# Ten of sixteen groups of normalized rows transposed by crossbar DMA, and the last row tile stored in two halves

**Profiler page.** The page is one execution under the profiler, slowest core; times in us unless marked ns, Lnnn a source line. Parts: engine busy times, 40 slices in busy tenths (PEclk is TensorE's granted clock), DMA queues, the critical chain, the costliest instruction groups (busy, mean ns, idle before and its releaser), DMA issues.

```text
span 2539.8 us, 44023 instructions; the slowest of 8 cores (2527.9 to 2539.8 us)
## 1 busy us (share of the span) xinstructions
PE 2513.7 (99%) x15531; PEld 1490.1 (59%) x15531; DVE 1582.4 (62%) x2492; ACT 959.3 (38%) x2173; POOL 428.5 (17%) x327
## 2 busy tenths in 40 slices
PE   7999999999999999999999999999999999999999
PEld 3544444544444888888888887444444444444444
DVE  4665777678688555555555556766665656666663
ACT  3667666555444556556555564000000000000000
POOL 0011110001120464121121110111111111111110
PEclk9999999999999999999999999999999999999999
DMA  9566674334343522332232233344555554544452
GB/s 262 188 197 197 225 216 147 133 118 138 111 137 121 142 101 100 115 120 101 101 117 103 115 109 105 116 153 154 158 171 171 170 167 161 162 154 154 154 154 102
DMA packets 104375, 369.33 MB, mean 145 GB/s; under 512 B 11440, under 2 KB 27840, under 8 KB 90592
## 3 DMA queue, kind: packets, MB, share of 16 engines
q1 hardware_dynamic: 64448, 227.99, 26.4%
q0 software_dynamic: 21280, 73.50, 9.9%
q10 hardware_dynamic: 18432, 65.02, 8.2%
HBM read 251.09 MB, written 117.47 MB: 145 GB/s over the span
## 4 chain that ended last, share of the span: by engine, by line
PE 97%; DVE 1%; DMA 1%; issue 0%; ACTq 0%; ACT 0%; DVEq 0%
PE ps L1430 30%; PE ps L1346 29%; PE ps L1238 18%; PE ps L1225 9%; PE ps L1438 7%; PE ps L1336 2%; PE ps L1205 1%; PE ps L1244 1%; DMA w2s<-wkt 1%; PE ps L1402 0%; ACTq L1071 0%; PE ps L1251 0%; DVE r L882 0%; ACT xnt L1066 0%; DVE w2s L880 0%
## 5 line engine op out<-in xcount | busy, mean ns | idle before, releaser
L1346 PE MATMUL ps<-xnt,w1s 128*128 128x256 bf16 (+1 forms) x3840 | 478.2, 273 | 0.1
L1238 PE MATMUL ps<-xnt,r 128*128 128x512 bf16 (+3 forms) x2304 | 470.2, 363 | 0.0
L842 DVE COPY ps<-ps 128x512 f32<-128x512 f32 x360 | 251.8, 700 | 338.8 <-PE ps L1346 334.6
L1158 ACT ACTIVATE r<-ps,b1l 128x256 f16<-128x256 f32 x944 | 370.7, 482 | 208.0 <-DVE ps L846 208.0
L1346 PEld LDWEIGHTS ps<-xnt,w1s 128*128 128x128 fp8e4 x3840 | 375.7, 98 | 44.0 <-issue 0.3
L1176 ACT ACTIVATE ps<-ps 128x512 f32<-128x512 f32 x96 | 55.9, 583 | 905.0 <-PE ps L1438 841.7
L1346 PE MATMUL ps<-xnt,w2s 128*128 128x256 f16 (+1 forms) x2880 | 373.2, 273 | 0.5 <-DVE ps L842 0.5
L1238 PEld LDWEIGHTS ps<-xnt,r 128*128 128x128 bf16 x2304 | 218.7, 98 | 226.5 <-issue 6.6
L1346 PEld LDWEIGHTS ps<-xnt,w2s 128*128 128x128 fp8e4 x2880 | 281.7, 98 | 33.6 <-issue 1.0
L698 DVE TENSOR_REDUCE r<-ps 128x1 f32<-128x512 f32 (+3 forms) x288 | 184.9, 645 | 142.5 <-PE ps L1238 132.9
L1043 ACT ACTIVATE ps<-ps,r 128x512 f32<-128x512 f32 (+3 forms) x288 | 180.5, 627 | 165.9 <-DVE r L698 165.2
(11 more groups left out here) (150 smaller groups left out, 2767.5 us busy)
## 6 DMA issues: line engine op xcount, KB each, us to landing
hs<-r SPq DMA_DIRECT2D x60, 1024.0 KB, 5.2
r<-x SPq DMA_DIRECT2D x93, 512.0 KB, 5.5
xnt<-xs SPq DMA_DIRECT2D x30, 1024.0 KB, 6.4
w1s<-hs ACTq DMA_DIRECT2D x60, 512.0 KB, 9.4
r<-hs ACTq DMA_DIRECT2D x60, 512.0 KB, 8.0
w2s<-x SPq DMA_DIRECT2D x35, 512.0 KB, 4.8
w2s<-w1t POOLq DMA_DIRECT2D x32, 512.0 KB, 6.2
xs<-xnt SPq DMA_DIRECT2D x16, 1024.0 KB, 4.6
```

The lines of the kernel that those rows point to most:

```text
L842: v.tensor_copy(bank(fbank(R, dst)), bank(fbank(R, src))).then_inc(v_k, 1)
L1158: a.activation(h6(hc(i, u // 2))[:, :, g, t % 4, h], w, AF.Gelu, bias=b1l[:, t + 16 * g:t + 16 * g + 1]).then_inc(a_g, 1)
L1238: m = t.matmul(b, qt[:, o:o + 128], xnt[:, c * 4096 + j * 512:c * 4096 + j * 512 + w], start=j == 0, stop=j == NJ - 1)
L1346: k = t.matmul(bank(fbank(R, which))[:, q * 256:(q + 1) * 256], w[:, j, f * 128:(f + 1) * 128], x[:, j, :], start=fresh and q == 0 and j = ...
```

**Starting point.**

- median time: 2534.85 us (2532.91 to 2535.54, 3 runs)
- span of the profiled execution, slowest core (core 7): 2539.8 us
- spans of the 8 cores in it: 2527.9 to 2539.8 us
- TensorE matmul (PE) busy: 2513.7 us, 99%
- VectorE (DVE) busy: 1582.4 us, 62%
- ScalarE (ACT) busy: 959.3 us, 38%
- GpSimd (POOL) busy: 428.5 us, 17%
- share of PE in the chain that ended last: 97%
- granted TensorE clock, core 7: 0.995 of full speed
- traffic with HBM: 251.09 MB read, 117.47 MB written

**Computes.**

```python
def _layernorm(x, axis=-1, eps=1e-5):
    m = jnp.mean(x, axis=axis, keepdims=True)
    v = jnp.var(x, axis=axis, keepdims=True)
    return (x - m) / jnp.sqrt(v + eps)

def _L0_attn_ref(X, Wq, bq, Wk, bk, Wv, bv):
    Q = X @ Wq + bq
    K = X @ Wk + bk
    V = X @ Wv + bv
    S_ = jnp.einsum('bqd,bkd->bqk', Q, K)
    S_ = jnp.tril(S_) / dk                      # dk = sqrt(1024)
    A = jax.nn.softmax(S_, axis=2)
    return jnp.einsum('bqk,bql->bql', A, V)     # = rowsum(A) * V

def _L0_ffn_ref(x, W1, b1, W2, b2):             # _ternary: -1, 0, 1 by a threshold from mean |W|
    h = jnp.einsum('bsd,fd->bsf', x, _ternary(W1)) + b1
    h = jax.nn.gelu(h, approximate=False)
    return jnp.einsum('bsf,df->bsd', h, _ternary(W2)) + b2

xn = _layernorm(x, axis=-1)                     # x: (16, 4096, 1024) f32
x = x + _L0_attn_ref(xn, ...) + _L0_ffn_ref(xn, ...)
```

**Modification.** For the groups in `XBAR` (5 to 9 and 11 to 15) the sync engine issues four transposing DMAs, one for each row tile, from `xnb` to the slot of `xnt`. They wait for the normalization, and from group 8 on for the store of the slot's earlier contents and for the scores that read them. TensorE's transposes and ScalarE's copies of these groups are gone; whoever waited for them waits for the DMAs' semaphores, one for even and one for odd groups. Groups 0 to 4 and 10 go as before. In the third stage the row tile that is finished last is stored in two halves of its columns: the right one when its part is there, the left one behind the store of its neighbour.

```diff
@@ -23,6 +23,7 @@
 NZ = 10
 RING = (6, 7, 0, 1, 2, 3)
 FIRST = (4, 5, 2, 3)
+XBAR = (5, 6, 7, 8, 9, 11, 12, 13, 14, 15)
 
 
 class Steps:
@@ -190,6 +191,7 @@
     d_xo = [sem(f"d_xo{i}") for i in range(4)]
     d_out = [sem(f"d_out{i}") for i in range(4)]
     d_rs = sem("d_rs")
+    d_t = [sem("d_t0"), sem("d_t1")]
     d_rr = [sem(f"d_rr{i}") for i in range(2)]
     d_w2d = sem("d_w2d")
     d_w2q = sem("d_w2q")
@@ -315,21 +317,29 @@
     trans_at, dot_at = {}, {}
     for m in range(2, NG):
         for i in range(4):
+            if m not in XBAR:
+                k = (0, 1, 1, 2)[i] if m % G == 2 else i
+                trans_at.setdefault((m - 2, k), []).append(4 * m + i)
             if m == G:
-                trans_at.setdefault((G - 1, 4 + i), []).append(4 * m + i)
                 dot_at[G - 2, 2 * i] = 4 * m + i
             elif m == G + 1:
-                trans_at.setdefault((G - 1, 18 + i), []).append(4 * m + i)
                 dot_at[G - 1, 20 + 2 * i] = 4 * m + i
             elif m % G == 2:
-
-                trans_at.setdefault((m - 2, (0, 1, 1, 2)[i]), []).append(4 * m + i)
                 dot_at[m - 2, i] = 4 * m + i
             else:
-                trans_at.setdefault((m - 2, i), []).append(4 * m + i)
                 dot_at[m - 2, 2 * i] = 4 * m + i
 
 
+
+    onpe = [q for q in range(NT) if q // 4 not in XBAR]
+
+    def turned(q):
+
+        return sum(p <= q for p in onpe)
+
+    def crossed(n):
+
+        return 64 * sum(m <= n and m % 2 == n % 2 for m in XBAR)
 
     A_TILES = ([(dt, 0, dt) for dt in range(4)] + [(dt, 1, (5, 6, 7, 4)[dt]) for dt in range(4)] +
                [(4 + dt, 0, dt) for dt in range(4)] + [(4 + dt, 1, (6, 7, 0, 1)[dt]) for dt in range(4)])
@@ -457,8 +467,22 @@
 
         def keep(n):
 
-            sp.wait_ge(a_xt, 4 * n + 4)
+            if n in XBAR:
+                sp.wait_ge(d_t[n % 2], crossed(n))
+            else:
+                sp.wait_ge(a_xt, turned(4 * n + 3))
             sp.dma_start(xs_h.ap()[n * 128:(n + 1) * 128, :], xnt[:, (n % G) * 4096:(n % G + 1) * 4096]).then_inc(d_xs, 16)
+
+        def cross(n):
+
+            if n >= G:
+                sp.wait_ge(d_xs, 16 * (n - G + 1))
+                sp.wait_ge(pe_s, tb(G - 1) + 4 * (n - G) + 4)
+            slot = xnt[:, (n % G) * 4096:(n % G + 1) * 4096].rearrange("p (j c) -> p j c", j=NJ)
+            for i in range(4):
+                sp.wait_ge(v_xn, 4 * n + i + 1)
+                sp.dma_start_transpose(slot[:, :, i * 128:(i + 1) * 128], xnb[:, i * 1024:(i + 1) * 1024]
+                                       ).then_inc(d_t[n % 2], 16)
 
         for o in range(8):
             sp.dma_start(wqf[:, o * 1024:o * 1024 + 512], wqt_h.ap()[o * 128:(o + 1) * 128, 0:512]).then_inc(d_wq[o], 16)
@@ -476,6 +500,8 @@
         keep(1)
         load_x(3)
         for n in range(NG):
+            if n + 2 in XBAR:
+                cross(n + 2)
             if n + 2 < NG:
                 keep(n + 2)
             if n == G - 1:
@@ -491,7 +517,7 @@
                          rrt[32 * b:32 * b + 32, :].rearrange("i (c j) -> i c j", c=2)).then_inc(d_rs, 16)
 
         sp.wait_ge(d_w2d, 16 * NFT)
-        sp.wait_ge(pe_t, NT)
+        sp.wait_ge(pe_t, len(onpe))
         sp.wait_ge(v_dot, NT)
         sp.wait_ge(v_w, 64)
         sp.wait_ge(pe_s, tb(NG))
@@ -556,6 +582,11 @@
 
                 sp.wait_ge(v_xv, 6 * (P + 1 - 1))
                 load_xv(k // 4 + 1)
+            if k == NT - 2:
+
+                sp.wait_ge(v_o, taken(P, "B"))
+                sp.dma_start(out_h.ap()[q * 128:(q + 1) * 128, 512:1024], xo[k % 4][:, 512:1024]).then_inc(d_out[k % 4], 16)
+                continue
             if k < 2:
 
                 sp.wait_ge(v_b0, k + 1)
@@ -569,8 +600,11 @@
             if k % 2 == 1 and 2 <= P and P + 2 < 2 * NG:
                 sp.wait_ge(v_xv, 6 * (P - 1))
                 load_rr(P + 2)
+        q = row_tile(NT - 2)
+        sp.wait_ge(v_o, taken(NT // 2 - 1, "D"))
+        sp.dma_start(out_h.ap()[q * 128:(q + 1) * 128, 0:512], xo[(NT - 2) % 4][:, 0:512]).then_inc(d_out[(NT - 2) % 4], 16)
         for s in range(4):
-            sp.wait_ge(d_out[s], 16 * ((NT - 1 - s) // 4 + 1))
+            sp.wait_ge(d_out[s], 16 * ((NT - 1 - s) // 4 + 1 + (s == (NT - 2) % 4)))
 
 
     def pool_prog(gp):
@@ -611,7 +645,7 @@
                     gp.wait_ge(v_w, i + 1)
                     gp.dma_start(w2d_h.ap()[(i - 32) * 128:(i - 31) * 128, :], w_dst(i)).then_inc(d_w2d, 16)
         gp.wait_ge(v_w, 64)
-        gp.wait_ge(pe_t, NT)
+        gp.wait_ge(pe_t, len(onpe))
         gp.wait_ge(v_dot, NT)
 
         gp.wait_ge(v_df, 8)
@@ -673,7 +707,10 @@
             v.wait_ge(a_rs, q // 4 + 1)
             if q >= 4:
 
-                v.wait_ge(pe_t, q - 3)
+                if q // 4 - 1 in XBAR:
+                    v.wait_ge(d_t[(q // 4 - 1) % 2], crossed(q // 4 - 1))
+                else:
+                    v.wait_ge(pe_t, turned(q - 4))
                 v.wait_ge(v_dot, q - 3)
             v.tensor_scalar(xnb[:, i * 1024:(i + 1) * 1024], x_tile(q), mv[:, 2 * i:2 * i + 1], rstd[:, i:i + 1],
                             ALU.subtract, ALU.mult).then_inc(v_xn, 1)
@@ -1062,8 +1099,8 @@
 
                 a.wait_ge(v_wk, 16)
             slot = xnt[:, (n % G) * 4096:(n % G + 1) * 4096].rearrange("p (j c) -> p j c", j=NJ)
-            a.wait_ge(pe_t, q + 1)
-            a.activation(slot[:, :, i * 128:(i + 1) * 128], bank16(4 + q % 2).rearrange("p (j c) -> p j c", j=NJ), AF.Copy
+            a.wait_ge(pe_t, turned(q))
+            a.activation(slot[:, :, i * 128:(i + 1) * 128], bank16(4 + turned(q) % 2).rearrange("p (j c) -> p j c", j=NJ), AF.Copy
                          ).then_inc(a_xt, 1)
 
 
@@ -1199,10 +1236,10 @@
     def tensor_prog(t):
         def transpose(q):
             t.wait_ge(v_xn, q + 1)
-            if q >= 2:
-                t.wait_ge(a_xt, q - 1)
+            if turned(q) > 2:
+                t.wait_ge(a_xt, turned(q) - 2)
             for j in range(NJ):
-                k = t.transpose(bank16(4 + q % 2)[:, j * 128:(j + 1) * 128],
+                k = t.transpose(bank16(4 + turned(q) % 2)[:, j * 128:(j + 1) * 128],
                                 xnb[:, q % 4 * 1024 + j * 128:q % 4 * 1024 + (j + 1) * 128], ident[:])
             k.then_inc(pe_t, 1)
 
@@ -1219,7 +1256,10 @@
         def query(n, e):
             slot = (n % G) * 4096
             b = bank(ring("q", n, e))
-            t.wait_ge(a_xt, 4 * n + 4)
+            if n in XBAR:
+                t.wait_ge(d_t[n % 2], crossed(n))
+            else:
+                t.wait_ge(a_xt, turned(4 * n + 3))
             bank_free("q", n, e)
             for j in range(NJ):
                 k = t.matmul(b, aw[:, j * 1024 + e * 128:j * 1024 + (e + 1) * 128],
@@ -1325,7 +1365,6 @@
 
 
         t.wait_ge(v_w, 32)
-        t.wait_ge(a_xt, NT)
         for m in range(NFT):
             f = m // 2 + 16 * (m % 2)
             if m == 2:
```

**Predicted.** TensorE was taken as the bound, busy 2513.7 of 2539.8 us with 97% of the chain of waits. Sum: 2534.85 - 17.7 (transposes) - 1 (end) + 1.5 (small waits) = 2517.7, about 2518 us; range 2513 to 2531.

**Effect.** New time over old: 0.9925, so faster.

The changed kernel takes 2515.57 us (median of 4 runs, 2514.74 to 2516.8), against 2534.11 us before in the same session (2532.91 to 2535.54): the ratio is 0.9925, with a 95% interval of 0.991 to 0.994, or 18.5 us less. In later runs the cores of one die at times had a far lower clock (down to 0.82); all times and ratios here leave those runs out.

The account below looks back on a forecast made before the run.

Parts of the forecast that it names:

- Each row tile takes 0.44 us of TensorE, 40 of them 17.7 us, all on the path: First stage, between scores: taking 40 of 64 transposed row tiles off TensorE, 0.44 us each, saves 17.7 us.
- ScalarE's copies count for nothing: First stage: ScalarE's 40 copies of transposed tiles go too, but ScalarE has slack, so no gain is counted.
- Only half of one store waits for the last sum, which gives 1 us: Kernel end: half of one store waits for VectorE's last sum, instead of two 512 KB stores; 1 us off, an estimate.
- 1 to 2 us for small waits for the crossbar: First stage: allowance for small added waits for the transposing DMAs, entered in the sum as 1.5 us.
- Four transfers land within 13 us at group 11: Group 11, the tightest place: four 256 KB DMAs have 13 us; plain 512 KB ones land in about 5 us.
- Groups 5 to 8 and 12 to 15 have more scores before them and so more time: First stage: these groups' transposing DMAs have more time to land than group 11's, about 13 us; no separate cost.
- The way to a slower kernel: Transposing DMAs several times below plain rate, 20 us or more per group; TensorE and VectorE stand, near 2550 us; slower 0.10.

**Why the prediction was right.**

The forecast was 2518 us, 17 us below, and 2515.6 us was measured. The main cause of the gain is the one it named: 40 row tiles' worth of transposes left TensorE, which is the engine that sets the time. With the transposing DMAs (the crossbar) kept and those transposes run as idle work on TensorE, the kernel took 2532.5 us instead of 2515.6: set against the kernel before, 16.2 of the 18.5 us were gone. One step, that the groups 5 to 8 have time to spare, missed, and two terms of the sum were mis-sized.

- *Each row tile takes 0.44 us of TensorE, 40 of them 17.7 us, all on the path.* Held: on core 3 the query products of group 8 come 8.9 us earlier after 20 tiles, once the start is set off (from the first query product at 55.88 us to 414.22 before, from 54.12 to 403.52 after: 358.34 and 349.40 us), and 8.9 / 20 is 0.447 us each, 17.9 us for 40. (40 x 0.44 is 17.6, not 17.7; nothing hangs on it.) The five early groups alone gave 8.2 us, the five late ones alone 8.8 us, the end set off.
- *ScalarE's copies count for nothing.* Held: in the run with idle transposes those 40 copies stayed away, and it took 2532.5 us, where the split store alone, with all 64 copies, took 2532.8 us.
- *Only half of one store waits for the last sum, which gives 1 us.* The mechanism held, the price, for which the forecast gave no working, was too small by half: with the split store alone the kernel took 2532.8 us against 2534.9, and the traces have 5.04 us from the last sum to the end before and 3.10 after, 1.9 us less. One store of 256 KB hangs on that sum where there were two of 512 KB: the neighbour's store, which was held back by the order of issue, goes out 4.3 us ahead (2508.55 against 2512.87).
- *1 to 2 us for small waits for the crossbar.* The size came out near (1.5 us in the sum, 0.8 us measured on seven of eight cores), but by luck: no core waited for the crossbar in the profiled run. The wait that grew is the one for the weight sum (VectorE makes it, and TensorE needs it within group 8's query products), from 0.5 to 1.3 us. With the idle transposes beside the crossbar it was 0.5 us again, so it isn't a delay by DMA traffic there: TensorE comes earlier, VectorE's chain ahead of the sum doesn't. On core 3 it was 3.7 us, since two weight loads landed late (VectorE waited 1.29 and 0.91 us for them; one of them took 16.0 us, which is the 0.6% of the span that the core's chain of waits spends on such a load). Behind that wait 88 matmuls took 20.71 us where the same took 19.15, and the mean granted clock from 416 to 437 us was 0.92 instead of 1.00: a part of that stretch ran at the lower of the clock's two levels, 1.2 GHz. That core lost 4.7 us in all, 3.1 us of longer wait and 1.6 us of clock. It was the slowest of the profiled run. Its gain was 16.6 us, close to the forecast of 17, but that too is partly luck: 1.8 us of it is an earlier first query product (54.12 against 55.88), and the start moves by up to 6 us between the cores of one trace.
- *Four transfers land within 13 us at group 11, and may be twice as slow as plain ones.* Held, but with hardly anything to spare. On core 3 TensorE asked 13.1 us after the end of the normalization (455.10 to 468.17). The four needed 11.8 us from the first issue to the landing (455.70 to 467.51), that is 1.05 MB at 89 GB/s, issue included; the first row tile was ready at about 452.9 already, but the sync engine issued four loads of x first (453.00 to 455.50). TensorE came 0.7 us after the landing. Over the kernel a transfer of 256 KB landed 6.3 us after its issue in the median, a plain load of 512 KB from x after 6.4 us: half the bytes in the same time. The "about 5 us" of the forecast was read from the quickest loads: the page before has 4.8 and 5.5 us for loads of 512 KB on the sync engine's queue, but 6.2 to 9.4 us on the others. The Trainium skill ("DMA: Bandwidth & Descriptors", section "Latency and other measured facts") states 261 GB/s for a transposing DMA with a non-contiguous middle dimension; here it was a third of that, and the measurement decides.
- *Groups 5 to 8 and 12 to 15 have more scores before them and so more time.* For 12 to 15 it held: on core 3 they landed 8 us or more before TensorE asked. For group 6 this step missed, since more time was there but the transfers were slower too: its four took 14.7 to 21.7 us to issue on the eight cores, where those of group 11 took 8.5 to 9.9 us. Group 9 took 8.9 to 14 us, and 21.0 us on core 3; groups 5, 7 and 8 took 7 to 10 us as the late ones do, but for 13.8 and 12.9 us of groups 7 and 8 on core 3. Weight loads run in that stretch too, and on core 3 the DMA engines were busy for 0.97 of the time between 200 and 400 us against 0.57 from 425 to 640 us; that the traffic is what slows the transfers is likely, but no run shows it by itself. With the five early groups alone crossed, TensorE waited 7.0 us for group 6 on one core, and that run took 2530.5 us instead of about 2524.5.
- *The way to a slower kernel: a group takes 20 us or more, and the short groups 11 to 13 stand still.* Its first half exists, but not at the groups named: on core 3 group 6 took 32.8 us from the first issue to the landing (204.57 to 237.39), and TensorE came 1.0 us later still; group 11 took 11.8 us. Where the time is really too short the wait comes as described: with group 10 crossed as well, which has 4.5 us of scores, TensorE waited 4.4 to 6.8 us and the kernel took 2523.3 us against 2535.8 of the kernel before in the same session, so about 6 of the 18.5 us are lost. That is one group; three such would, by an estimate of 3 x 6 us, have eaten the gain.

What stays open: the sum of the parts on the seven other cores, 17.9 + 1.9 - 0.8 = 19.0 us, is 0.5 us over the measured 18.5, which is within the spread of the runs; from the first query product to the end cores 0, 1 and 2 gained 16.3, 18.3 and 19.6 us. The late weight loads behind the wait of 3.7 us were seen on one core of 24, in the traces of the three kernels that cross the early groups without idle work; why there, and whether the crossbar caused them, wasn't examined, nor why the early transfers differ so much from core to core.

**What to carry to other kernels.**

Where TensorE never waits, a transpose on it is on the path in full (here 0.447 us for a row tile of eight); moving it to transposing DMAs gave about that time back, as each group landed before it was asked for. So list for each group the time between the last normalization and the first use, and set against it the measured time of issue and landing with the traffic of that stretch (here 12 us for 1 MB in the quiet part and 18 to 33 us for group 6 in the busy one): groups that are too short stay on TensorE. A median over the kernel hides such a group, and so can one trace: look at the slowest core. A wait can cost more than itself: behind waits of 3.7 to 7.0 us the granted clock was lower for a while and the next matmuls took 1.3 to 2.4 us longer, behind one of 2.4 us they took their usual 8.8 us. At the end of a kernel, look at which stores really depend on the last result and issue the others first.

**What the runs showed of the hardware.**

The transposing DMAs of core 3 in the changed kernel (min, median and max of the issue on the sync engine in ns; then of the time to landing):

```profile
L484 SPq DMA_TRANSPOSE xnt<-r x40: 1217/2018/7842, 163.1 to 600.2; - x40
...
DMA to landing us min/median/max: 3.0/6.3/20.6
```

A transposing DMA held the sync engine's queue for 1.2 to 7.8 us, 2.0 us in the median, where a plain store in the same queue took 0.33 us. Four in a row occupied the sync engine for 5.3 to 21.7 us, and no other issue of that engine falls between the four. They are also cut small: the page counts 53696 packets under 512 bytes, against 11440 before, for 10.4 MB more traffic (379.77 MB against 369.33 MB), none of it with HBM (251.09 MB read and 117.47 MB written in both). The DMA share rose by far more than the bytes:

```profile
200.00:400.00 200.00, 200.00 (x1060) 1.00 0.71 216
400.00:425.00 25.00, 24.47 (x127) 1.00 0.51 150
425.00:640.00 215.00, 215.00 (x1199) 1.00 0.37 124
```

```profile
200.00:400.00 200.00, 200.00 (x973) 1.00 0.97 231
400.00:425.00 25.00, 21.33 (x98) 0.93 0.86 164
425.00:640.00 215.00, 215.00 (x1092) 1.00 0.57 159
```

(Core 3 before, then after, by stretches: stretch in us, length, TensorE's busy time and matmuls, granted clock, DMA share, GB/s.) Between 200 and 400 us the traffic grew by 15 GB/s, or 7%, and the share of time in which the DMA engines were busy from 0.71 to 0.97; on the other cores the traffic grew by 11 to 13% and the share from between 0.67 and 0.70 to between 0.83 and 0.94.

Some other transfers were slower in that stretch. The loads of 512 KB of `w1t` into `w2s` that fall into it (3 to 7 on a core) landed after 5.6 to 6.4 us before (a core's median), after 5.4 to 6.4 us with the late groups alone crossed, after 5.6 to 7.5 us with the split store alone, after 6.8 to 15.6 us in the changed kernel and after 7.5 to 16.8 us with the early groups alone. For the loads of `w1t` into the staging buffer `r` no slowing is shown: over the whole kernel their median was 5.5 to 7.4 us on the cores of the changed kernel, and 5.5 to 7.2 us with the split store alone, where nothing is crossed.
